# A second norm taken into the drain of a delta net and into the first layer iterations; layer 0 loaded early

**Profiler page.** One profiled execution on the slowest core, in us unless ns is written; L12 is line 12 of the kernel. 1 busy time (PEld: TensorE's weight loads), 2 busy tenths in 40 slices (PEclk: granted clock), 3 DMA queues, 4 the chain that ended last, 5 costly groups with the idle time before them and its releaser, 6 DMA issues.

```text
span 5275.2 us, 227280 instructions
## 1 busy us (share of the span) xinstructions
PE 4898.4 (93%) x99564; PEld 3472.6 (66%) x99564; DVE 3670.2 (70%) x5124; ACT 3186.8 (60%) x4817; POOL 3450.1 (65%) x3537
## 2 busy tenths in 40 slices
PE   5999999999999859999999999999999999999998
PEld 3777777777777636666666666666666666666665
DVE  3666666666666557777777777777777777777775
ACT  3666666666666536666655565565655555555554
POOL 2677667676777456666666666766666666766664
PEclk6999999999999989999999999999999999999999
DMA  1000000000000022222232222222222223222222
GB/s 47 3 3 3 3 3 3 3 3 3 3 3 3 19 81 61 61 60 64 60 81 64 64 64 80 62 62 58 61 80 57 64 64 85 59 70 56 62 66 57
DMA packets 154399, 238.86 MB, mean 45 GB/s; under 512 B 42698, under 2 KB 53320, under 8 KB 152392
## 3 DMA queue, kind: packets, MB, share of 16 engines
q1 hardware_dynamic: 153416, 224.32, 16.1%
HBM read 24.96 MB, written 4.19 MB: 6 GB/s over the span
## 4 chain that ended last, share of the span: by engine, by line
PE 52%; ACT 6%; issue 4%; DVE 3%; POOL 2%; SPq 0%; DMA 0%; POOLq 0%; DVEq 0%; ACTq 0%
PE banks L167 43%; PE banks L171 9%; ACT L1907 1%; ACT arena L1812 1%; ACT arena L1841 1%; POOL arena L2179 1%; DVE arena L2053 1%; DVE arena L2051 1%; DVE arena L2049 1%; ACT arena L1887 1%; DVE arena L2058 1%; ACT arena L1903 1%; POOL arena L2149 1%; ACT arena L1892 1%; ACT arena L1882 1%
## 5 line engine op out<-in xcount | busy, mean ns | idle before, releaser
L167 PE MATMUL banks<-arena 64*32 64x64 f32 (+7 forms) x92652 | 4103.6, 249 | 316.6 <-issue 49.7
L167 PEld LDWEIGHTS banks<-arena 64*64 64x64 f32 (+3 forms) x92652 | 2731.9, 132 | 1460.5 <-issue 943.0
L2149 POOL TENSOR_TENSOR arena<-arena 128x1024 f32<-128x1024 f32 x384 | 904.0, 2365 | 410.4 <-DVE arena L1988 410.4
L171 PE MATMUL banks<-arena 128*128 128x128 f32 x6528 | 904.5, 280 | 57.0 <-POOL arena L2179 17.8
L171 PEld LDWEIGHTS banks<-arena 128*128 128x128 f32 x6528 | 727.3, 142 | 253.2 <-issue 99.5
L2179 POOL TENSOR_TENSOR arena<-arena 128x1024 f32<-128x1024 f32 x384 | 725.5, 1905 | 18.3
L1979 DVE TENSOR_TENSOR arena<-banks,arena 128x1024 f32<-128x1024 f32 x384 | 464.6, 1210 | 258.6 <-ACT arena L1812 240.6
L2186 POOL TENSOR_TENSOR arena<-arena 128x1024 f32<-128x1024 f32 x192 | 368.9, 1921 | 336.6 <-DVE arena L2023 330.4
L2002 DVE TENSOR_REDUCE arena<-banks 128x16 f32<-128x1024 f32 x192 | 235.2, 1225 | 409.6 <-PE banks L167 401.3
L1988 DVE TENSOR_TENSOR arena<-banks,arena 128x512 f32<-128x512 f32 x768 | 490.8, 680 | 1.2 <-POOL arena L2149 1.2
L1083 DVE SCALAR_TENSOR_TENSOR arena<-banks,arena 128x256 f32<-128x256 f32 x768 | 368.3, 480 | 164.4 <-ACT arena L851 135.0
(11 more groups left out here) (122 smaller groups left out, 4514.2 us busy)
## 6 DMA issues: line engine op xcount, KB each, us to landing
arena<-arena SPq DMA_DIRECT2D x1152, 128.0 KB
arena<-arena SPq DMA_DIRECT2D x672, 64.0 KB
arena<-in_Wqkv SPq DMA_DIRECT2D x6, 1536.0 KB
arena<-in_Wo SPq DMA_DIRECT2D x6, 512.0 KB
outT<-arena SPq DMA_DIRECT2D x1, 2048.0 KB, 6.8
arena<-outT SPq DMA_DIRECT2D x8, 256.0 KB, 4.6
outT<-arena SPq DMA_DIRECT2D x8, 256.0 KB, 2.3
arena<-in_W SPq DMA_DIRECT2D x6, 341.0 KB
```

The costliest lines, as they stand in the source:

```text
L167: return e.matmul(o, lhsT, rhs, start=start, stop=stop, skip_group_check=True)
L171: return e.transpose(o, i, mat["ident"][0:n, 0:n])
L2149: e.tensor_tensor(T1, T1, T2[i], ALU.add).then_inc(sg(f"g_rope{i}"), 1)
```

**Old kernel.**

| what | value |
|---|---|
| median of three runs | 5286.45 us |
| the three runs | 5287.79, 5286.45, 5272.28 us |
| time of the profiled execution | 5277.09 us |
| its span | 5275.2 us |
| PE busy | 4898.4 us (93%) |
| DVE busy | 3670.2 us (70%) |
| POOL busy | 3450.1 us (65%) |
| ACT busy | 3186.8 us (60%) |
| chain that ended last | PE 52% |

**Task.**

```python
x = x + _L0_attn_ref(_layernorm(x), Wq, Wk, Wv, Wg, Wo, ...)      # gated delta net
x = x + _L0_ffn_ref(_layernorm(x), Wqkv, q_scale, k_scale, ...)   # six layers, below
def _L0_ffn_ref(x, ...):
    for i in range(6):
        x = attn_layer(shift_tokens(x), Wqkv[i], q_scale[i], k_scale[i], Wo[i]) + x
        x = ffn_layer(shift_tokens(x), ln_g[i], ln_b[i], W1[i], b1[i], W2[i], b2[i]) + x
    return x
def _layernorm(x):
    m, v = x.mean(-1), x.var(-1)
    return (x - m) / sqrt(v + 1e-5)
```

**Patch.** Five edits, which depend on one another through where buffers lie.

1. `resid` now lies where `xn` (the first norm's result) was, and the whole arena is laid out again, so that layer 0's weights and tables have places whose former content is dead before the delta net ends. 
2. Sequences 0 to 5 (`LAST` = 6) are normed inside the delta net. x1 of a pair of sequences is complete well before the end, and the three empty projection units after the last (p = 96 to 98, four steps each) do for two sequences each: centre matmul, ACT square, mean matmul, ACT copy of the centred values over x1, and one DVE operation that copies the variance out of the bank. That is 12 matmuls of 128x512, 12 ACT instructions and 6 on DVE. The root and the scaling come later: `early_root` (ACT: Ln, Exp) and `early_scale` (DVE: five operations, all from the arena into the arena) stand for sequence 0 after the last `silu_gate` and the last `sum_o` of the delta net, for sequence 1 at the start of the first layer iteration, for 2 and 3 in its middle, for 4 at the start of the second and for 5 in its middle. At the boundary only sequences 6 and 7 are normed, in four banks of their own.
3. x1 is stored in four DMAs, one for each pair of sequences; `mid_done` waits neither for the store nor for the norm.
4. Layer 0's Wqkv is loaded when the projections are done, and rope table, mask and scales after the last gate projection (`early_loads`). POOL's casts and `prepare(0)` run before the boundary (`start_pool`). The other 14 loads of layer 0 come right after it. Layer 1's loads move to the fourth sequence of layer 0 and its `prepare` to iteration 6, as in the other layers.
5. x1 is reloaded one iteration later than before (`FIRST_OUT`), since its place has another owner until then.

```diff
-        def norm_act(e, base):
+        def root_act(e, base, s):
+            j = base + s
+            r = ln_tmp(base, s)[:, 1, :]
+            e.wait_ge(sg("ln_var"), j + 1)
+            e.activation(r, ln_bank(base, s, 1), ACT.Ln, bias=eps_all).then_inc(sg("ln_log"), 1)
+            e.wait_ge(sg("ln_log"), j + 1)
+            e.activation(r, r, ACT.Exp, scale=-0.5).then_inc(sg("ln_root"), 1)
...
+        def early_pe(e, s, k):
+            if k == 0:
+                e.wait_ge(sg("x1"), TILES // 4 * (s // 2 + 1))
+                e.wait_ge(sg("v_taps"), 8 * NHALF)
+                if s:
+                    e.wait_ge(sg("early_dve"), s)
+                mm(e, psum[:, 0, :], mat["centre"], x1[:, s, :]).then_inc(sg("early_pe"), 1)
+            else:
+                e.wait_ge(sg("early_act"), s + 1)
+                mm(e, psum[:, 0, :], mat["mean"], early_tmp(s, 0)).then_inc(sg("early_pe"), 1)
...
+        def early_root(e, s):
+            r = early_tmp(s, 0)
+            e.wait_ge(sg("early_dve"), s + 1)
+            e.activation(r, early_tmp(s, 1), ACT.Ln).then_inc(sg("early_act"), 1)
+            e.wait_ge(sg("early_act"), LAST + 2 * s + 1)
+            e.activation(r, r, ACT.Exp, scale=-0.5).then_inc(sg("early_act"), 1)
+
+        def early_copy(e, s, k):
+            if k == 0:
+                e.wait_ge(sg("parked"), 16 * (s // 2 + 1))
+                e.activation(x1[:, s, :], psum[:, 0, :], ACT.Copy).then_inc(sg("early_act"), 1)
...
                 e.activation(by_rows(of(SG_buf, i)), psum[:, 2, :], ACT.Silu).then_inc(sg("a_gate"), 1)
+                if i == TILES - 1:
+                    e.preload_act_table_set("natural_log_exp_and_others")
+                    early_root(e, 0)
...
+        def early_scale(e, s):
+            r, v = early_tmp(s, 0), early_tmp(s, 1)
+            e.wait_ge(sg("early_act"), LAST + 2 * s + 2)
+            e.tensor_tensor(v, v, r, ALU.mult).then_inc(sg("early_dve"), 1)
...
+            to_resid(e, s, x1[:, s, :], v).then_inc(sg("early_dve"), 1)
...
                 e.tensor_reduce(of(so_buf, i), of(OSQ_buf, i), AX, ALU.add).then_inc(sg("v_so"), 1)
+                if i == TILES - 1:
+                    early_scale(e, 0)
...
         def mid_done(e):
-            e.wait_ge(sg("parked"), 16)
-            e.wait_ge(sg("xn"), 2 * NSEQ)
+            e.wait_ge(sg("x1"), TILES)
             e.wait_ge(sg("first_col"), 1)
...
+        def early_loads(e):
+            e.wait_ge(sg("p_unit"), 4 * NHALF)
+            e.dma_start(weights[0]["qkv"], dram["Wqkv"][0]).then_inc(sg("ld_start"), 16)
+            e.wait_ge(sg("p_sg"), TILES)
+            e.dma_start(rope0, dram["c_rope"]).then_inc(sg("ld_start"), 16)
+            e.dma_start(mask_f, dram["c_mask"]).then_inc(sg("ld_start"), 16)
+            load_scales(e, 0).then_inc(sg("ld_start"), 16)
...
         def layers_sp(e):
-            e.dma_start(rope0, dram["c_rope"]).then_inc(sg("ld_rope"), 16)
-            e.dma_start(mask_f, dram["c_mask"]).then_inc(sg("ld_rope"), 16)
             layer_loads(e, 0)
-            layer_loads(e, 1)
...
         def layers_dve(e):
             e.wait_ge(sg("idents"), 1)
             for n in range(NJ + 1):
+                if 3 * n + 1 < LAST:
+                    early_scale(e, 3 * n + 1)
                 cosine(e, n, 0, 0)
...
                 subtract(e, n, 0)
+                for s in (3 * n + 2, 3 * n + 3):
+                    if s < LAST:
+                        early_scale(e, s)
                 add_attention(e, n - 1)
                 sum_exp(e, n, 0)
...
+        def start_pool(e):
+            started(e)
+            e.wait_ge(sg("v_dt"), TILES)
+            e.tensor_copy(mask_bf, mask_f)
+            e.tensor_copy(ident_bf, mat["ident"])
+            prepare(e, 0)
...
         def layers_pool(e):
...
-            prepare(e, 0)
-            prepare(e, 1)
             for n in range(NJ + 1):
-                if n % NSEQ == 6 and 2 <= n // NSEQ + 1 < DEPTH:
+                if n % NSEQ == 6 and n // NSEQ + 1 < DEPTH:
                     prepare(e, n // NSEQ + 1)
```

More of the change, by code:

```diff
@@ L283, in norm_pe @@
-                if not base and s % 2 and s > 1:
+                mean_pe(e, 0, s)
+                centre_pe(e, 0, s + 2)
+                if s % 2 and s > 1:
                     gates_pe(e, s // 2 - 1)
@@ L335, in setup_act @@
             e.activation(eg, psum[:, 4, 0:NG].rearrange("p (x h) -> p x h", h=GRP), ACT.Exp)
-            e.activation(kdmul, bank(5), ACT.Exp).then_inc(sg("eg"), 1)
+            e.activation(kdmul, bank(5), ACT.Exp).then_inc(sg("gate_act"), 1)
             for q in range(2):
@@ new lines, in build, with place @@
+        x1_at = Arena(arena_t, base_mark + NSEQ * SEQ, base_mark)
+        late = [Arena(arena_t, fv + HALF_SET, fq + 3 * HALF_SET), Arena(arena_t, fv + 5 * HALF_SET, fv + 3 * HALF_SET), Arena(arena_t, fq + HALF_SET, fq)]
+        soon = [Arena(arena_t, fq + 3 * HALF_SET, fq + HALF_SET), Arena(arena_t, fv + 3 * HALF_SET, fv + HALF_SET), front, Arena(arena_t, a_mark, w_o_mark),
+                Arena(arena_t, COLS, rope_at.cols)]
+        def place(homes, *shape):
+            n = int(np.prod(shape))
+            return [h for h in homes if h.at + n <= h.cols][0].take(*shape)
@@ new lines, in take @@
+        def take(*shape):
+            return place(soon, *shape)
+        rope0, qk_scale = start_at.take(4, NBLK, DH), start_at.take(2, DH)
+        mask_f = start_at.take(2, 64)
+        G = place(late, 3, SEQ)
+        weights = [{"qkv": qkv_at.take(3 * INNER), "rope": rope_at.take(4, NBLK, DH)}, {"qkv": x1_at.take(3 * INNER), "rope": x1_at.take(4, NBLK, DH)}]
+        for W, homes in zip(weights, (soon, late)):
+            W.update({"out": place(homes, 8, DIM), "w1": place(homes, 2 * FF), "w2": place(homes, 3, DIM), "ln": place(homes, 2), "b1": place(homes, 6), "b2": place(homes, 1)})
@@ L1525, in build @@
+        stat_buf, guess_buf = [take(2, HEADS) for _ in range(2)], [take(2, HEADS) for _ in range(2)]
+        mx, sm_buf = take(2, 8), [take(HEADS) for _ in range(2)]
+        eps_col = eps_all
+        LT = place(late, 2, SEQ)
+        XN = place(late, SEQ)
+        SUM_buf = [weights[0]["qkv"][:, s * SEQ:(s + 1) * SEQ] for s in range(NSEQ - 2)]
         SUM_buf += [rope0.rearrange("p a b d -> p (a b d)")[:, i * SEQ:(i + 1) * SEQ] for i in range(2)]
@@ L2273, in _ @@
             delta_pool(e)
+            start_pool(e)
+            e.wait_ge(sg("g_prep"), 1)
             e.wait_ge(sg("x1"), TILES)
```

281 lines of the change are left out of this document (172 added, 109 removed).

**Predicted.** PE was taken to limit the delta net's last iterations, nothing the boundary. 54.6 - 10.2 - 3.4 - 8.5 - 7.4 - 2 - 10.6 = 12.5 us less gave 5274 for the median; range 5254 to 5292 (8 in 10).

**Effect.** Run time went down by 0.6%.

| | median, us | runs | ratio to before, 95% interval |
|---|---|---|---|
| the changed kernel, first measurement | 5250.5 (before 5284.2) | 5244.0 to 5255.9 | 0.994, 0.9919 to 0.996 |
| the same, measured again later, with its own runs of the kernel before | 5252.7 (before 5275.3) | 5249.3 to 5263.7 | 0.9959, 0.9946 to 0.9971 |

What follows compares the result with a forecast made beforehand.

Steps and rivals of the forecast that it cites:

- Nothing is taken for: Whole kernel: x1's four stores, the reload one iteration later, setup and the granted clock were priced at zero.
- The granted clock: At the boundary: 0.80 and 0.50, priced at nothing because PE had hardly any work there.
- The change itself: Whole kernel: all terms summed to 12.5 us less, 5274 for the median.
- insertions mostly hidden: Rival, drain to layer 0: added work falls mostly into idle time, gain 28 us, 5258; chance 0.18.
- The boundary: From x1 complete to `floor_sums`: two sequences left to norm, loads early, 20.2 instead of 74.8, 54.6 us less.
- Drain and tail: Delta net's end: 10.2 us more for PE's 12 added matmuls, 3.4 more for sequence 0's root and scaling; 13.6.
- First iteration: First layer iteration: sequences 2 and 3 between `subtract` and `sum_exp`, their roots behind `exp_scores`, 8.5 us more.
- Second: Second layer iteration: sequences 4 and 5 delay `cosine` and `add_attention`, 7.4 us more.
- Exclusion of DVE and POOL: Insertions beside POOL's work: 2 us more, upper bound 4.8; exclusion in full as a rival, 5277, chance 0.07.
- Layer 0: Layer 0 now carries layer 1's loads and `prepare(1)`: 10.6 us more, from the difference between layers 0 and 1.

Runs made afterwards that it cites:

- experiment 1: Already met waits at the head of PE's stream: 22 instructions in the kernel before, 5271.5 us (before 5288.7); 64 or 234 in the changed kernel, 5221.9 or 5294.4.
- experiment 2: Already met waits where PE awaits the gates, for equal places modulo 256: 72 instructions in the kernel before, 5231.9 us; 50 in the changed kernel, 5220.8.
- experiment 6: Changed kernel without the norm of sequences 0 to 5, read only up to the first gelu table load: 1937.5 us, 40.8 earlier.
- the two pairs with equal places: Kernel before plus 72 instructions against changed plus 50 (5231.9, 5220.8 us); kernel before against changed plus 234, less its waits in setup (5288.7, 5272.4).
- Experiment 5: Changed kernel with layer 0's first loads issued behind x1's last store, casts and `prepare(0)` behind them: 5270.9 us, ratio 0.9982 to the kernel before.
- Experiment 3: Changed kernel with ACT's roots of sequences 2 to 5 computed early, in the first layer iteration: 5234.7 us, ratio 0.9895 to the kernel before.

**Why the prediction missed, step by step.**

- **The step that failed** is the list of what costs nothing, the paragraph "Nothing is taken for", and the sum behind it: layers 1 to 5 have no term, so they were taken to stay as they are, and PE's further instructions have no price. PE's stream grew by 22 instructions, and these alone gave the kernel before 17.2 us (experiment 1), and in the pair of experiment 2 the difference between 22.6 and 11.1. The trace of before held the sign: PE's waits by "issue", 45.5 us in 35 places, which the prediction does not use.
- **The granted clock** stands in the same paragraph, for the boundary alone. It cost 5.7 us more of PE's time in the first two iterations (experiment 6), and the tail's last groups of matmuls took 2.05 where they had taken 1.06 and 1.13.
- **The change itself**, 12.5: 11.1 and 16.3 in the two pairs with equal places. That this is so near is in part luck, since two errors offset each other: from the last silu load to the first gelu load the change gives 18.7 us by the first traces and 17.3 in the pair, where the sum had 23.1, and layer 0 loses 5.2 and 7.2, where it had 10.6. The rival whose time came nearest, "insertions mostly hidden" with 5258, is not what happened: without the moved work the first gelu load comes 40.8 us sooner.
- **The boundary**, 54.6: right, with both chains (norm and loads) at the ends that the sum gave; right to the tenth by luck, since the stretch is 73.0 to 74.8 us in the three profiled executions with the old boundary and 20.2 to 21.4 in those with the new one. Experiment 5 shows that the early loads alone are worth 5.9 of it. The rest is two sequences in place of eight, the store that is no longer waited for, and layer 1's loads and `prepare` taken out (from `cosine` to `floor_sums` it is 5.0, where it was 17.8); no run separates these.
- **Drain and tail**, 13.6: counted from the last silu load 14.3, in the pair 16.3, by experiment 6 15.3. The mechanism was right; the half clock in the tail was not in it.
- **First iteration**, 8.5: 8.4. **Second**, 7.4 and 2 for contention: 13.2. The waits came where the forecast had them. Too small were contention and the clock: PE's wait behind sequence 4 was 5.17 and not 1.6, of which 3.6 are DVE's operations beside `normalise`, and the matmuls behind both waits ran at half clock. The wait behind sequence 5 was 4.69, less than the 5.8.
- **Exclusion of DVE and POOL**, 2, with 4.8 as the upper bound: 3.6 on DVE with sequence 4, in PE's way, and 0.8 on POOL's `norm_o` in the tail, where POOL waited for `gate_o` in any case. That is near the upper bound, which had `normalise` beside two of the insertions; it met one. Experiment 3 has a second such place.
- **Layer 0**, 10.6: 5.2, and 7.2 in the clean pair. The difference of layers 0 and 1 of before, from which it was taken, held 4.3 us of layer 1's stalls beside the loads and `prepare`.

**What to carry to other kernels.**

Read an engine's waits by "issue" before predicting a change that alters the number of its instructions: if they are more than a few microseconds, part of the result may be a shift of its stream, and a version of both kernels with the same places modulo 256 separates the two. Where work is put into gaps of one engine, place its producer as early as that engine allows: the roots cost 17 us by standing behind `exp_scores`, and in ACT's own idle time PE waits only 3 us more than without the moved work (18.1 and 15.0 us idle from `floor_sums` to the gelu). A step taken off a queue is worth only what the next thing in that queue does not take back, as the tail showed.

**What the runs showed of the hardware.**

- **PE waits at the ends of its instruction packets.** A 16 KB packet holds 256 instructions; stalls of 0.9 to 4.3 us stand 1.2 to 1.7 us behind the end of a packet, with a median of 0.7 us for the 128 instructions ahead of them. They sum to 49 us in layers 1 to 5 of the kernel before, 37 to 55 in the kernels whose stream has its length or 22 more modulo 256, and 18 to 20 in the four that have 72 or 86 more. In an iteration with weight loads one such stall, mostly 1.7 to 3.6 us, stayed at every shift that ran.
- **Runs did not scatter less for having fewer stalls.** On one chip nine runs of the kernel before lie within 9 us, and the two kernels of experiment 2, with under half of its stalls, scatter by 12 and 15.
- **A DVE operation with two operands from the arena waits for POOL's whole instruction**: 2.22 to 2.28 us for an operation of 0.69, beside POOL's `normalise` pieces, which take 1.9 by themselves, in the changed kernel and in experiment 3. The Trainium skill says so ("SBUF — State Buffer", section "SBUF: two separate sides"), and these rows agree.
